# One program block for attention and experts, with the row count awaited on SyncE

## The chip, the cores and the metric

One core of one Trainium2 chip runs the whole kernel. The metric is the device time of one execution in microseconds (us); lower is better. Median of three runs before the change: 711.07 us (710.04 to 711.3). The engines are named as in the profile: PE (TensorE), DVE (VectorE), ACT (ScalarE), POOL (GpSimd), SP (SyncE). Each has its own instruction stream, and they meet only at semaphores.

## The reference

One transformer layer on `x` of shape (8, 512, 128), all in float32:

```python
x = x + attn(layernorm(x), Wq, bq, Wk, bk, Wv, bv, Wo, bo)     # 16 heads of 8, softmax over 512 keys
x = x + ffn(layernorm(x), Wr, br, W1, b1, W2, b2, gamma, beta)

def ffn(t):                                      # 8 experts, 2 for each token
    logits = t @ Wr.T + br
    top_v, top_i = top_k(logits, 2);  w = softmax(top_v)
    o_e = relu(t @ W1[e].T + b1[e]) @ W2[e].T + b2[e]
    return layernorm(t + sum_over_the_two_e(w_e * o_e)) * gamma + beta
```

The 4096 tokens give 8192 pairs of token and expert.

## The kernel before

`layer` allocates what both parts keep and calls `attention`, then `experts`. Each of them opens a program block of its own (`nc.Block()`) with one program for each engine. A block ends for all engines together: each engine drains, reports, and goes on into the next block when POOL, which collects the reports, has released it. In the trace this stands under the last line that the engine ran before, L171 between the two blocks and L944 at the end of the kernel.

**Attention** runs beats over the 8 batches. Behind each batch comes routing: normed rows with their gate and goal are put into `xrow`, POOL works out a slot in an expert's region of the DRAM table `sent` for each pair, and issues 8 row scatters (L490, 128 rows each) for each batch, 64 in all; each adds 16 to the semaphore `rows_sent`. At the end DVE writes `table`, the count of turns of each expert. SP and ACT then store 4 tails each (L299, empty lots behind the last row of an expert), every engine reads the 8 counts into registers (`count_turns`, L165), SP waits for the tails, and POOL waits for the last row scatter (L497: `pool.wait_ge(rows_sent, 16 * 2 * TILES * B)`). These are the last steps of the block.

**Experts** runs one lot of 256 rows in a turn, in loops of which the counts of the table set the length; there are 36 lots. SP loads the lot (L1016), once `lot_turned` and `goals_taken` say that the buffer is free. For the first lot DVE gives both with memsets (L1111 to L1113). PE turns the lot (L1187), ACT takes the high part `xh` (L1089), DVE the low part `xl` (L1118), PE makes the hidden layer (L1199 to L1201), ACT the relu (L1097), PE the output (L1208), DVE adds the bias from `b2b` and multiplies by the gate (L1137, L1143), and POOL scatters the results in two halves to `results` (L1060, 72 in all). Before its first turn POOL also sets two constants and issues two small stores (`unread`, L1052). ACT loads the bias `b2b` (512 KB) and `gammab` (64 KB), which the first turn's DVE work and the last norm need, on its own queue behind a wait:

```python
act.wait_ge(lot_loaded, 16)
act.dma_start(b2b[:], ...).then_inc(b2_loaded, 16)
act.dma_start(gammab[:], ...).then_inc(b2_loaded, 16)
```

When all results are stored, SP fetches them (L1031), and the second norm and the stores of `out` (L1041) end the kernel. POOL's last work is the scale and shift of the norm of the last batch (L1075).

Of the kernel before, what the change touches and what calls it, by code (L numbers as in the profile page):

```python
# [128 lines left out]
def layer(nc, x, Wq, bq, Wk, bk, Wv, bv, Wo, bo, Wr, br, W1, b1, W2, b2, gamma, beta, out):  # L129
# [5 lines left out]
    with ExitStack() as ctx:  # L135
        def sb(name, shape, dt=F32):
            return ctx.enter_context(nc.sbuf_tensor(name, shape, dt))

        kept = Kept(
            xres=sb("xres", [P, B * TILES, D]),  # L140
            xn2=sb("xn2", [P, B * TILES, D]),
            ident=sb("ident", [P, P]),
            fill=sb("fill", [P, E]),
            w1h=sb("w1h", [P, E * FC, P], F32R),
            w1l=sb("w1l", [P, E * FC, P], F32R),
            w2t=sb("w2t", [P, E * FC, D]),
            b1c=sb("b1c", [P, E * FC]),
            beta=sb("beta", [P, D]),
            table=sb("table", [P, 2 * E], I32))
        attention(nc, x, Wq, bq, Wk, bk, Wv, bv, Wo, bo, Wr, br, W1, b1, W2, beta, kept, sent, parts)  # L150
        experts(nc, gamma, b2, kept, sent, results, unread, out)


class Kept:


    def __init__(self, xres, xn2, ident, fill, w1h, w1l, w2t, b1c, beta, table):
# [11 lines left out]
def attention(nc, x, Wq, bq, Wk, bk, Wv, bv, Wo, bo, Wr, br, W1, b1, W2, beta, kept, sent, parts):  # L169
    xres, ident, fill = kept.xres, kept.ident, kept.fill  # L170
    with ExitStack() as ctx:  # L171
        def sb(name, shape, dt=F32):
            return ctx.enter_context(nc.sbuf_tensor(name, shape, dt))

        def sem(name):
            return ctx.enter_context(nc.semaphore(name))

        def psum(name, banks=1):
            return ctx.enter_context(nc.psum_tensor(name, [P, banks, 512], F32))

        qs = sb("qs", [P, QUADS, S], F32R)
        ks = sb("ks", [P, QUADS, 4, S], F32R)
        vst = sb("vst", [P, 2, TILES, H, 16])
        pt = sb("pt", [P, PT_SLOTS, 4, S])
        pvs = sb("pvs", [P, S])
        onorm = sb("onorm", [P, TILES, D])
        rden = sb("rden", [P, TILES, 4])
        mneg = sb("mneg", [P, 2, TILES * 4])
        shift_rows = sb("shift_rows", [TILES * 4, 2, P], F32R)
        xt, ot, xt2 = sb("xt", [P, 2, S]), sb("ot", [P, S]), sb("xt2", [P, S])  # L190
        high, low = sb("high", [P, 2, S], F32R), sb("low", [P, 2, S], F32R)
        stats = sb("stats", [P, TILES, 6])
        moments = sb("moments", [P, TILES, 2])
        vareps = sb("vareps", [P, TILES])
        rstd = sb("rstd", [P, TILES])
        power = sb("power", [P, TILES])
        eps = sb("eps", [P, TILES])
        zero4, minus_mean, shift = sb("zero4", [P, TILES]), sb("minus_mean", [P, TILES]), sb("shift", [P, TILES])
        minus_mean2, shift2 = sb("minus_mean2", [P, TILES]), sb("shift2", [P, TILES])

        wraw = kept.xn2[:, 0:4, :]
        borow = kept.xn2[0:1, 4, :]
        wrraw = kept.xn2[0:E, 19, :]
        b1raw = kept.xn2[0:E * FC, 18, :]
        bvb = kept.xn2[:, 5, :]

        def xn_of(b):

            at = TILES * (b if b > 0 else 2)
            return kept.xn2[:, at:at + TILES, :]  # L210

        wt = sb("wt", [P, 4, P])
        brrow = sb("brrow", [1, E])
        bcols = sb("bcols", [P, 3])
        ones = sb("ones", [1, P])
        brb = sb("brb", [P, E])
        wrt = sb("wrt", [P, E])
        xrow = sb("xrow", [P, 2, TILES, ROW])
        stats2 = sb("stats2", [P, TILES, 6])
        moments2 = sb("moments2", [P, TILES, 2])  # L220
        vareps2, rstd2 = sb("vareps2", [P, TILES]), sb("rstd2", [P, TILES])
        logits = sb("logits", [P, TILES, E])
        top = sb("top", [P, TILES, 8])
        topi = sb("topi", [P, TILES, 8], U32)
        choice = sb("choice", [P, TILES, 2])
        gap, gexp, gsum = sb("gap", [P, TILES]), sb("gexp", [P, TILES]), sb("gsum", [P, TILES])
        iota8 = sb("iota8", [P, E])
        hot = sb("hot", [P, TILES, 2, E])
        load = sb("load", [P, TILES, E])
        before = sb("before", [P, P])  # L230
        ones_sq = sb("ones_sq", [P, P])
        counts = sb("counts", [P, 2, TILES, E])
        start = sb("start", [P, TILES, E])
        place = sb("place", [P, TILES, E])
        picked = sb("picked", [P, TILES, 2, E])
        zero_e = sb("zero_e", [P, E])
        placef = sb("placef", [P, TILES, 2])
        placeu = sb("placeu", [P, TILES, 2], U32)
        goal = sb("goal", [P, 2, TILES], U32)
        step = sb("step", [P, 2, TILES], U32)  # L240
        zero = sb("zero", [P, 2, TILES], U32)
        fence = sb("fence", [P, 2, TILES], U32)
        bob = sb("bob", [P, D])
        w1raw = pt[:, 0:2].rearrange("p a g (c d) -> p (a g c) d", d=D)
        w2raw = pt[:, 2:4].rearrange("p a g f -> p (a g) f")
        origin = sb("origin", [P, E])
        tokens = sb("tokens", [P, E])
        tokens_i = sb("tokens_i", [P, E], I32)
        tail = sb("tail", [P, HALVES, ROW])

        s_psum = psum("s_psum", S_BANKS)
        st_psum = psum("st_psum", ST_BANKS)
        pv_psum = psum("pv_psum")
        side_psum = psum("side_psum")

        w_loaded, b_loaded, x0_loaded, x1_loaded, x_loaded = (
            sem(n) for n in ("w_loaded", "b_loaded", "x0_loaded", "x1_loaded", "x_loaded"))
        ident_zero, ident_ready, consts_ready, pool_consts = (
            sem(n) for n in ("ident_zero", "ident_ready", "consts_ready", "pool_consts"))
        w_turned, w_ready, bvb_ready, cols_made, cols_ready = (  # L260
            sem(n) for n in ("w_turned", "w_ready", "bvb_ready", "cols_made", "cols_ready"))
        rows_blank, pv_blank = sem("rows_blank"), sem("pv_blank")
        stats_done, moments_done, vareps_done, rstd_done, xn_done = (
            sem(n) for n in ("stats_done", "moments_done", "vareps_done", "rstd_done", "xn_done"))
        s_made, max_done, shift_in = (sem(n) for n in ("s_made", "max_done", "shift_in"))
        st_made, exp_done, pv_made, pv_copied = (sem(n) for n in ("st_made", "exp_done", "pv_made", "pv_copied"))
        rden_done, o_normed = sem("rden_done"), sem("o_normed")
        side_made, side_high, side_done = (sem(n) for n in ("side_made", "side_high", "side_done"))
        parts_stored = [sem("k_stored"), sem("q_stored")]
        kq_in = [sem(f"kq_in{c}") for c in range(QUADS)]  # L270
        xbo_done = sem("xbo_done")
        shift_done, shift2_done = sem("shift_done"), sem("shift2_done")
        w1_loaded, w2_loaded, b1_loaded, later_loaded = (
            sem(n) for n in ("w1_loaded", "w2_loaded", "b1_loaded", "later_loaded"))
        turned, w_high, w_low = (sem(n) for n in ("turned", "w_high", "w_low"))
        chain, table_ready, tails_stored, tail_ready = (
            sem(n) for n in ("chain", "table_ready", "tails_stored", "tail_ready"))
        stats2_done, moments2_done, vareps2_done, rstd2_done, xn2_done, xn2_kept = (
            sem(n) for n in ("stats2_done", "moments2_done", "vareps2_done", "rstd2_done", "xn2_done", "xn2_kept"))
        top_done, topi_done, gap_done, gexp_done = (sem(n) for n in ("top_done", "topi_done", "gap_done", "gexp_done"))  # L280
        choice_done, gsum_done, gate1_done, hot_done, load_done = (
            sem(n) for n in ("choice_done", "gsum_done", "gate1_done", "hot_done", "load_done"))
        place_step, placeu_done = sem("place_step"), sem("placeu_done")
        goal_next, goal_set, rows_sent, step_ready = (
            sem(n) for n in ("goal_next", "goal_set", "rows_sent", "step_ready"))

        block = ctx.enter_context(nc.Block())

        def weights_bank(n):

            return st_psum[:, n % ST_BANKS]
# [13 lines left out]
        def _(sp):  # L305
# [61 lines left out]
            for T in range(FIRST_BEAT, LAST_BEAT + 1):  # L367
                beat(T)
# [874 lines left out]
```

## Time and profile before

| | us |
|---|---|
| median of 3 runs | 711.07 |
| the profiled execution | 708.79 |
| its span, first to last instruction | 707.1 |
| PE, DVE, ACT, POOL busy | 591.8, 488.1, 446.4, 228.1 |

Attention and routing take the first 498 us of the span, the boundary of the blocks lies between 498 and 515 us, the lots run from 515 to 670 us, and the last norm and the stores follow. Line numbers are those of the kernel before. An engine name with a q behind it (POOLq, SPq) is the engine's sequencer, which handles waits, branches, drains and the issue of transfers.

### The profile page before, as it was taken

To read this page: it belongs to the slowest core of one execution; us is meant where nothing else is said; L and a number is where in the kernel's file an instruction comes from. 1 tells how busy PE (TensorE), PEld (TensorE's weight loads), DVE (VectorE), ACT (ScalarE), POOL (GpSimd) and SP (SyncE) were. 2 spreads that over 40 slices of the span, in tenths; PEclk is the share of its full clock that TensorE was granted. 3 is DMA by queue.
4 is the path that set the end of the run, shared out by engine and by line. 5 is a ranking of instruction groups with operands and counts; after the bars stand their busy time and mean duration, and the time that the engine had idled before them with its cause. 6 is when DMAs were issued, how large, how long until landed. Compare 5 with 4: busy or idle time off the path is not lost. (4 is left out here: it accounts for less than half of the span.)

```text
span 707.1 us, 13196 instructions
## 1 busy us (share of the span) xinstructions
PE 591.8 (84%) x3750; PEld 314.0 (44%) x3750; DVE 488.1 (69%) x1319; ACT 446.4 (63%) x945; POOL 228.1 (32%) x381
## 2 busy tenths in 40 slices
PE   2889999999999999989989999983068998999580
PEld 1633333333334334333333434332068988888530
DVE  3588989989979988988988898712024444444367
ACT  2817887977968968968877877862034454544233
POOL 6100100332323313214224114134524444444444
PEclk9959999999999999999999999996569999999886
DMA  7652032133123023024023101000321222222193
GB/s 207 221 174 68 25 91 70 33 91 92 32 86 97 26 78 113 26 68 122 25 70 108 38 25 55 1 13 20 92 72 56 69 59 65 72 59 65 55 240 104
DMA packets 54216, 54.47 MB, mean 77 GB/s; under 512 B 8286, under 2 KB 37514, under 8 KB 54164
## 3 DMA queue, kind: packets, MB, share of 16 engines
q1 hardware_dynamic: 48372, 44.19, 22.3%
q0 software_dynamic: 4416, 8.53, 3.4%
q10 hardware_dynamic: 1376, 1.13, 0.5%
q8 instruction: 24, 0.39, 0.2%
q14 instruction: 28, 0.23, 0.1%
HBM read 29.01 MB, written 24.81 MB: 76 GB/s over the span
## 5 line engine op out<-in xcount | busy, mean ns | idle before, releaser
L643 DVE TENSOR_REDUCE mneg<-s_psum 128x1 f32<-128x512 f32 x512 | 325.2, 685 | 50.4 <-PE s_psum L810 48.0
L546 ACT ACTIVATE pt<-st_psum 128x512 f32<-128x512 f32 x512 | 279.5, 598 | 78.2 <-PE st_psum L826 74.5
L810 PE MATMUL s_psum<-ks,qs 64*128 64x512 f32 x512 | 202.5, 470 | 2.7 <-DVE mneg L643 1.4
L826 PE MATMUL st_psum<-qs,ks 64*128 64x512 f32 x512 | 196.5, 460 | 6.1 <-ACT pt L546 5.3
L896 PE MATMUL pv_psum<-pt,vst 128*16 128x512 f32 x1024 | 137.6, 611 | 0.0
L810 PEld LDWEIGHTS s_psum<-ks,qs 64*128 64x128 f32 x512 | 82.2, 190 | 114.5 <-DVE mneg L643 93.4
L826 PEld LDWEIGHTS st_psum<-qs,ks 64*128 64x128 f32 x512 | 79.9, 188 | 49.1 <-ACT pt L546 38.0
L1097 ACT ACTIVATE hid<-h_psum,b1c 128x256 f32<-128x256 f32 x144 | 56.9, 473 | 66.3 <-PE h_psum L1201 66.3
L1060 POOL DMA_INDIRECT results<-res,goal_now x72 | 70.1, 974 | 82.1 <-DVE res L1143 77.5
L1208 PE MATMUL y_psum<-w2t,hid 128*128 128x128 f32 x576 | 71.6, 278 | 0.0
L490 POOL DMA_INDIRECT sent<-xrow,placeu x64 | 62.5, 977 | 18.4 <-issue 18.4
L1208 PEld LDWEIGHTS y_psum<-w2t,hid 128*128 128x128 f32 x576 | 67.9, 193 | 0.3 <-ACT hid L1097 0.2
L1141 DVE COPY goal_now<-goals 128x1 uint32 x72 | 11.1, 154 | 62.7 <-DMA results<-res,goal_now 56.8
L1199 PE MATMUL h_psum<-xh,w1h 128*128 128x256 f32 x144 | 44.1, 306 | 1.2 <-DVE xl L1118 1.2
L1187 PE MATMUL x_psum<-ident,lot 128*128 128x128 f32 x74 | 16.5, 306 | 33.9 <-DMA lot<-sent 33.9
L1201 PE MATMUL h_psum<-xh,w1l 128*128 128x256 f32 x144 | 41.0, 285 | 0.0
L1200 PE MATMUL h_psum<-xl,w1h 128*128 128x256 f32 x144 | 41.0, 285 | 0.0
L461 POOL TENSOR_TENSOR vareps<-moments,eps 128x4 f32<-128x4 f32 x8 | 1.6, 202 | 108.8 <-DVE moments L726 108.8
L1089 ACT CAST xh<-x_psum 128x256 fp32r<-128x256 f32 x37 | 13.8, 373 | 35.1 <-PE x_psum L1187 34.3
L896 PEld LDWEIGHTS pv_psum<-pt,vst 128*16 128x16 f32 x1024 | 16.9, 94 | 38.1 <-ACT pt L546 25.4
L428 POOL TENSOR_TENSOR start<-fill,zero_e 128x8 f32<-128x8 f32 x8 | 1.6, 204 | 89.0 <-DVE counts L691 89.0
L1105 ACT ACTIVATE normed<-z,shift,rstd 128x128 f32<-128x128 f32 x32 | 13.2, 482 | 26.3 <-POOL shift L1075 26.3
(162 smaller groups left out, 697.4 us busy)
## 6 DMA issues: line engine op xcount, KB each, us to landing
parts<-high SPq DMA_DIRECT2D x32, 256.0 KB, 3.0
ks<-parts SPq DMA_DIRECT2D x128, 48.0 KB
qs<-parts SPq DMA_DIRECT2D x128, 48.0 KB
lot<-sent SPq DMA_DIRECT2D x37, 132.0 KB, 2.2
parts<-low SPq DMA_DIRECT2D x16, 256.0 KB, 3.5
got<-results SPq DMA_DIRECT2D x16, 256.0 KB, 5.2
xres<-in_L_attn_x_dram SPq DMA_DIRECT2D x8, 256.0 KB, 3.6
pt<-in_L_ffn_W_dram SPq DMA_DIRECT2D x1, 2048.0 KB, 14.4
```

The lines of the kernel that those rows point to most:

```text
L490: nc.gpsimd.indirect_dma_start(out=sent, out_offset=bass.IndirectOffsetOnAxis(ap=placeu[:, j, k:k + 1], axis=0), in_=xrow[:, k, j, :], in_ ...
L546: nc.scalar.activation(pt[:, n % PT_SLOTS, (g + 2) % 4, :], st_psum[:, k % ST_BANKS, :], ACT.Exp, scale=SCALE).then_inc(exp_done, 1)
L643: nc.vector.tensor_reduce(mneg[:, (n // 4) % 2, at:at + 1], s_psum[:, k % S_BANKS, :], AX_X, ALU.max, negate=True).then_inc(max_done, 1)
L810: mm(s_psum[:, k % S_BANKS, :], qs[rows, c, P * (n % 4):P * (n % 4) + P], ks[rows, c, g, :], start=True, stop=True).then_inc(s_made, 1)
L826: mm(st_psum[:, k % ST_BANKS, :], ks[rows, c, g, P * (n % 4):P * (n % 4) + P], qs[rows, c, :], start=True, stop=True).then_inc(st_made, 1)
L896: ins = mm(pv_psum[32 * g:32 * g + 16, 0, :], vst[:, b % 2, n % 4, 4 * (q % QUADS) + g, :], pt[:, n % PT_SLOTS, g, :], start=(n % 4 == 0), ...
L1060: nc.gpsimd.indirect_dma_start(out=results, out_offset=bass.IndirectOffsetOnAxis(ap=goal_now[:, h:h + 1], axis=0), in_=res[:, h, :], in_of ...
L1097: nc.scalar.activation(hid[:, f, :], h_psum[:, f, 0:SLOTS], ACT.Relu, bias=b1c[:, FC * e + f:FC * e + f + 1]).then_inc(relu_act, 1)
L1199: mm(dst, w1h[:, k, :], xh[:], start=True, stop=False)
L1200: mm(dst, w1h[:, k, :], xl[:], start=False, stop=False)
L1201: mm(dst, w1l[:, k, :], xh[:], start=False, stop=True).then_inc(h_made, 1)
L1208: ins = mm(y_psum[:, h, 0:D], hid[:, f, P * h:P * h + P], w2t[:, FC * e + f, :], start=(f == 0), stop=(f == FC - 1))
```

## The change

Both parts now return their five programs, and `layer` puts them behind one another in a single block. Attention's SBUF and PSUM tensors are still given back before those of the experts are allocated (`until_sorted`), so the addresses are as before. Three steps change for the engines: the boundary of the blocks is gone on all five; the wait for `rows_sent` moves from the end of POOL's attention program to the start of SP's expert program; and ACT's wait for `lot_loaded` ahead of `b2b` and `gammab` is gone.

```diff
@@ layer
-        attention(nc, x, Wq, ..., kept, sent, parts)
-        experts(nc, gamma, b2, kept, sent, results, unread, out)
+        with ExitStack() as until_sorted:
+            attention_of = attention(nc, ctx, until_sorted, x, Wq, ..., kept, sent, parts)
+        experts_of = experts(nc, ctx, gamma, b2, kept, sent, results, unread, out)
+        block = ctx.enter_context(nc.Block())
+
+        @block.sync
+        def _(sp):
+            attention_of.sync(sp)
+            experts_of.sync(sp)
...
@@ attention, the end of POOL's program
             for T in range(FIRST_BEAT, LAST_BEAT + 1):
                 beat(T)
             kept.count_turns("gpsimd", pool, table_ready)
-            pool.wait_ge(rows_sent, 16 * 2 * TILES * B)
@@ experts
-        block = ctx.enter_context(nc.Block())
...
     def sync(sp):
         turns, first = counts_of("sync", sp)
+        sp.wait_ge(kept.rows_sent, 16 * 2 * TILES * B)
...
     def scalar(act):
-        act.wait_ge(lot_loaded, 16)
         act.dma_start(b2b[:], ...).then_inc(b2_loaded, 16)
         act.dma_start(gammab[:], ...).then_inc(b2_loaded, 16)
```

SP's program, from the last count that it reads to its first load of a lot. Before:

```order
L165 TENSOR_LOAD table
L165 ISA x2
L171 UNCONDITIONAL_BRANCH [waits tails_stored]
L1008 UNCONDITIONAL_BRANCH [waits barrier_Pool_Activation_PE_DVE_SP_release]
L1019 UNCONDITIONAL_BRANCH
L1019 ISA
L1016 ISA [waits goals_taken,lot_turned]
L1016 DMA lot<-sent 128x2x132
```

And after:

```order
L202 TENSOR_LOAD table
L202 ISA x2
L1046 UNCONDITIONAL_BRANCH [waits rows_sent,tails_stored]
L1046 ISA
L1043 ISA [waits goals_taken,lot_turned]
L1043 DMA lot<-sent 128x2x132
```

The two branches of the boundary are gone, and `rows_sent` joins the wait for the tails ahead of the first load.

ACT's program at the same place, from the last count to the first work on a lot. Before:

```order
L165 TENSOR_LOAD table
L165 ISA x2
L171 UNCONDITIONAL_BRANCH
L1080 UNCONDITIONAL_BRANCH [waits barrier_Pool_Activation_PE_DVE_SP_release]
L1083 DMA b2b<-in_L_ffn_b_dram 128x1024 [waits lot_loaded]
L1084 DMA gammab<-in_L_ffn_gamma_dram 128x128
L1089 CAST xh<-x_psum 128x256 [waits lot_turned]
```

And after:

```order
L202 TENSOR_LOAD table
L202 ISA x2
L1107 DMA b2b<-in_L_ffn_b_dram 128x1024
L1108 DMA gammab<-in_L_ffn_gamma_dram 128x128
L1113 CAST xh<-x_psum 128x256 [waits lot_turned]
```

The two loads follow the last count at once, and no longer wait for the first lot.

POOL's program, from the last count to its loop over the lots. Before:

```order
L165 TENSOR_LOAD table
L165 ISA x2
L171 UNCONDITIONAL_BRANCH [waits rows_sent]
L1044 UNCONDITIONAL_BRANCH [waits barrier_Pool_Activation_PE_DVE_SP_gather]
L1046 MEMSET eps 128x4
L1047 MEMSET power 128x4
L1048 MEMSET zero4b 128x4
L1052 DMA unread<-zero4b 4x1x1 [waits const_ready]
```

And after:

```order
L202 TENSOR_LOAD table
L202 ISA x2
L1072 MEMSET eps 128x4
L1073 MEMSET power 128x4
L1074 MEMSET zero4b 128x4
L1078 DMA unread<-zero4b 4x1x1 [waits const_ready]
```

POOL passes from the row scatters to the expert program without a wait and without collecting reports. Its block end behind the last norm (L944 before, L135 after) is there in both.

## Rows read from the trace of the kernel before

**Rows 1.** Busy time, granted clock and DMA by stretch; the first line names the columns.
```profile
core 0: us, PE busy (x) PEld busy (x) DVE busy (x) ACT busy (x) POOL busy (x), PEclk, DMA share, GB/s
480.00:482.00 2.00, 0.00 (x0) 0.00 (x0) 1.55 (x9) 0.00 (x0) 1.39 (x3) 1.00 0.10 34
484.00:500.00 16.00, 4.00 (x16) 3.43 (x16) 3.77 (x31) 3.47 (x8) 6.65 (x19) 0.50 0.01 4
508.00:514.00 6.00, 0.00 (x0) 0.00 (x0) 0.00 (x0) 0.00 (x0) 0.00 (x0) 0.50 0.00 0
```

**Rows 2.** Timeline, 506 to 518 us: start, duration, engine, line, operation [idle before].
```profile
506.19 0.96 POOL L490 DMA_INDIRECT sent<-xrow,placeu  x1 [0.30 <-issue]
514.40 0.06 DVE L1111 MEMSET z<- 128x1 f32 x1 [16.12 <-PEq L171]
...
517.04 0.37 ACTq L1083 DMA_DIRECT2D b2b<-in_L_ffn_b_dram  x1
...
517.06 0.69 PE L1187 MATMUL x_psum<-ident,lot 128*128 128x128 f32 x2 [23.79 <-DMA lot<-sent]
517.44 0.46 ACTq L1084 DMA_DIRECT2D gammab<-in_L_ffn_gamma_dram  x1
517.93 0.37 ACT L1089 CAST xh<-x_psum 128x256 fp32r<-128x256 f32 x1 [26.85 <-PE x_psum L1187]
```

**Rows 3.** Sequencers at the boundary (L171): count, ns min/median/max, first and last start.
```profile
L171 POOLq COMPARE_BRANCH  x1: 43/43/43, 508.6 to 508.6; - x1
L171 POOLq DRAIN  x1: 5300/5300/5300, 508.8 to 508.8; - x1
L171 ACTq DRAIN  x1: 8/8/8, 508.8 to 508.8; - x1
L171 SPq COMPARE_BRANCH  x1: 33/33/33, 509.0 to 509.0; - x1
...
L171 SPq EVENT_SEMAPHORE  x1: 17/17/17, 514.3 to 514.3; - x1
```

**Rows 4.** Chain that ended last, 505 to 530 us: start, duration, what.
```profile
514.74 2.28 DMA lot<-sent
...
521.81 0.43 PE x_psum L1187 x2
...
525.73 2.35 DMA results<-res,goal_now
...
529.67 4.06 DMA results<-res,goal_now
```

**Rows 5.** DMA issues, 517.2 to 520 us: count, KB each, us to landing.
```profile
lot<-sent SPq DMA_DIRECT2D x1, 132.0 KB, 3.3
gammab<-in_L_ffn_gamma_dram ACTq DMA_DIRECT2D x1, 64.0 KB, 3.4
```

**Rows 6.** Sequencers at the end of the kernel (L944).
```profile
L944 POOLq DRAIN  x1: 6619/6619/6619, 700.2 to 700.2; - x1
...
L944 SPq DRAIN  x1: 7/7/7, 706.3 to 706.3; - x1
```

**Rows 7.** Timeline, 668 to 707 us: POOL's last scatter and last instruction.
```profile
667.63 0.97 POOL L1060 DMA_INDIRECT results<-res,goal_now  x1 [0.90 <-DVE res L1143]
...
700.25 0.44 POOL L1075 TENSOR_TENSOR shift<-minus_mean,rstd 128x4 f32<-128x4 f32 x1
```

**Rows 8.** Sequencer of POOL at the start of the kernel (L1233).
```profile
L1233 POOLq DRAIN  x1: 187/187/187, 0.4 to 0.4; - x1
```

**Rows 9.** Groups with transfers issued by POOL: count | busy us, mean ns | idle.
```profile
L1060 POOL DMA_INDIRECT results<-res,goal_now x72 | 70.1, 974 | 82.1 <-DVE res L1143 77.5
L490 POOL DMA_INDIRECT sent<-xrow,placeu x64 | 62.5, 977 | 18.4 <-issue 18.4
...
L1052 POOL DMA_DIRECT2D unread<-zero4b x2 | 1.1, 572 | 0.4 <-POOL zero4b L1048 0.4
```

**Rows 10.** Sequencers reading the counts (L165): last start of the reads.
```profile
L165 SPq TENSOR_LOAD <-table x8: 265/279/930, 503.6 to 508.5; - x8
```

More of the change, by code:

```diff
@@ L166, in count_turns, with attention @@
                             for e in range(E)]
[L169 removed]
+def attention(nc, ctx, until_sorted, x, Wq, bq, Wk, bk, Wv, bv, Wo, bo, Wr, br, W1, b1, W2, beta, kept, sent, parts):
     xres, ident, fill = kept.xres, kept.ident, kept.fill
[L171 to L285, printed above, removed]
[L287 to L934 removed]
@@ new lines, in sb, with sem, psum @@
+    def sb(name, shape, dt=F32):
+        return until_sorted.enter_context(nc.sbuf_tensor(name, shape, dt))
+    def sem(name):
+        return ctx.enter_context(nc.semaphore(name))
+    def psum(name, banks=1):
+        return until_sorted.enter_context(nc.psum_tensor(name, [P, banks, 512], F32))
+    qs = sb("qs", [P, QUADS, S], F32R)
+    ks = sb("ks", [P, QUADS, 4, S], F32R)
+    vst = sb("vst", [P, 2, TILES, H, 16])
+    pt = sb("pt", [P, PT_SLOTS, 4, S])
+    pvs = sb("pvs", [P, S])
+    onorm = sb("onorm", [P, TILES, D])
@@ new lines, in attention @@
+    rden = sb("rden", [P, TILES, 4])
+    mneg = sb("mneg", [P, 2, TILES * 4])
+    shift_rows = sb("shift_rows", [TILES * 4, 2, P], F32R)
+    xt, ot, xt2 = sb("xt", [P, 2, S]), sb("ot", [P, S]), sb("xt2", [P, S])
+    high, low = sb("high", [P, 2, S], F32R), sb("low", [P, 2, S], F32R)
+    stats = sb("stats", [P, TILES, 6])
+    moments = sb("moments", [P, TILES, 2])
+    vareps = sb("vareps", [P, TILES])
+    rstd = sb("rstd", [P, TILES])
+    power = sb("power", [P, TILES])
+    eps = sb("eps", [P, TILES])
@@ new lines, in attention @@
+    iota8 = sb("iota8", [P, E])
+    hot = sb("hot", [P, TILES, 2, E])
+    load = sb("load", [P, TILES, E])
+    before = sb("before", [P, P])
+    ones_sq = sb("ones_sq", [P, P])
+    counts = sb("counts", [P, 2, TILES, E])
+    start = sb("start", [P, TILES, E])
+    place = sb("place", [P, TILES, E])
+    picked = sb("picked", [P, TILES, 2, E])
+    zero_e = sb("zero_e", [P, E])
+    placef = sb("placef", [P, TILES, 2])
+    placeu = sb("placeu", [P, TILES, 2], U32)
+    goal = sb("goal", [P, 2, TILES], U32)
@@ new lines, in attention @@
+    step = sb("step", [P, 2, TILES], U32)
+    zero = sb("zero", [P, 2, TILES], U32)
+    fence = sb("fence", [P, 2, TILES], U32)
+    bob = sb("bob", [P, D])
+    w1raw = pt[:, 0:2].rearrange("p a g (c d) -> p (a g c) d", d=D)
+    w2raw = pt[:, 2:4].rearrange("p a g f -> p (a g) f")
+    origin = sb("origin", [P, E])
+    tokens = sb("tokens", [P, E])
+    tokens_i = sb("tokens_i", [P, E], I32)
+    tail = sb("tail", [P, HALVES, ROW])
+    s_psum = psum("s_psum", S_BANKS)
+    st_psum = psum("st_psum", ST_BANKS)
@@ new lines, in attention @@
+    pv_psum = psum("pv_psum")
+    side_psum = psum("side_psum")
+    w_loaded, b_loaded, x0_loaded, x1_loaded, x_loaded = (
+        sem(n) for n in ("w_loaded", "b_loaded", "x0_loaded", "x1_loaded", "x_loaded"))
+    ident_zero, ident_ready, consts_ready, pool_consts = (
+        sem(n) for n in ("ident_zero", "ident_ready", "consts_ready", "pool_consts"))
+    w_turned, w_ready, bvb_ready, cols_made, cols_ready = (
+        sem(n) for n in ("w_turned", "w_ready", "bvb_ready", "cols_made", "cols_ready"))
@@ new lines, in attention @@
+    parts_stored = [sem("k_stored"), sem("q_stored")]
+    kq_in = [sem(f"kq_in{c}") for c in range(QUADS)]
+    xbo_done = sem("xbo_done")
+    shift_done, shift2_done = sem("shift_done"), sem("shift2_done")
+    w1_loaded, w2_loaded, b1_loaded, later_loaded = (
+        sem(n) for n in ("w1_loaded", "w2_loaded", "b1_loaded", "later_loaded"))
+    turned, w_high, w_low = (sem(n) for n in ("turned", "w_high", "w_low"))
+    chain, table_ready, tails_stored, tail_ready = (
+        sem(n) for n in ("chain", "table_ready", "tails_stored", "tail_ready"))
@@ new lines, in attention, with weights_bank, store_tails @@
+    goal_next, goal_set, step_ready = (sem(n) for n in ("goal_next", "goal_set", "step_ready"))
+    rows_sent = kept.rows_sent
+    def weights_bank(n):
+        return st_psum[:, n % ST_BANKS]
+    def store_tails(eng, first):
+        eng.wait_ge(table_ready, 1)
+        eng.wait_ge(tail_ready, 2)
+        for e in range(first, E, 2):
+            free = eng.value_load(kept.table[0:1, E + e:E + e + 1], min_val=e * REGION, max_val=e * REGION + N)
+            eng.dma_start(sent[ds(free, SLOTS), :].rearrange("(h p) c -> p h c", p=P), tail[:])\
+                .then_inc(tails_stored, 16)
@@ new lines, in beat @@
+                    ins = nc.scalar.activation(xn_of(b)[:, j:j + 1, :], xres[:, tiles(b, j, 1), :], ACT.Identity,
+                                               bias=shift[:, j:j + 1], scale=rstd[:, j:j + 1])
+                ins.then_inc(xn_done, 1)
+            if (b := once(T, 29)) is not None:
+                if b > 0:
+                    act.wait_ge(rows_sent, 16 * 2 * TILES * b)
+                else:
+                    act.wait_ge(step_ready, 2)
+                act.wait_ge(shift2_done, b + 1)
+                for j in range(TILES):
+                    ins = nc.scalar.activation(xrow[:, 0, j:j + 1, 0:D], xres[:, tiles(b, j, 1), :],
+                                               ACT.Identity, bias=shift2[:, j:j + 1], scale=rstd2[:, j:j + 1])
+                ins.then_inc(xn2_done, 1)
@@ new lines, in beat @@
+            if (b := once(T, 30)) is not None:
+                act.wait_ge(xn2_done, b + 1)
+                nc.scalar.copy(xrow[:, 1, :, 0:D], xrow[:, 0, :, 0:D])
+                nc.scalar.copy(kept.xn2[:, tiles(b), :], xrow[:, 0, :, 0:D]).then_inc(xn2_kept, 1)
+            for n in expert_weights(T):
+                act.wait_ge(turned, n + 1)
+                src = weights_bank(n).rearrange("p (c d) -> p c d", c=FC)
+                dst = kept.w1h if n < E else kept.w2t
+                at = FC * (n % E)
+                nc.scalar.copy(dst[:, at:at + FC, :], src).then_inc(w_high, 1)
```

1604 lines of the change are left out of this document (814 added, 790 removed).

## Prediction

> **What bounds the kernel now.** I read the busy time by stretch first, then the sequencers at the boundary of the blocks, then the chain of waits on either side of it. Between 508 and 514 us nothing runs: five engines at 0.00 and a DMA share of 0.00 [rows 1]. DVE stands still for 16.12 us in front of its first memset of the experts, and what ends that is the boundary [rows 2]. The sequencers name the cause. ACT is through its own drain at 508.8 and SP passes its wait for the tails at 509.0; POOL passes its wait for `rows_sent` at 508.6, then drains from 508.8 for 5.30 us, and only behind that, at 514.3, are the others released [rows 3]. SP issues the first lot at 514.74; the lot lands 2.28 us later and the first result scatter goes out at 525.73 [rows 4]. From there on the lots run at the pace of the scatters, and the change touches nothing in them. So the place to price is the path of SP's first load, and beside it everything that POOL's drain did.
>
> The kernel ends at a second drain of POOL, and that matters as much. It starts at 700.2 and takes 6.619 us, to 706.82, while SP, which waits for the stores, is done at 706.3 [rows 6]. POOL's drain is the last thing to end, by 0.5 us.
>
> **The change part by part.**
>
> *The boundary goes.* SP is free behind its wait for the tails at 509.0 plus 0.03, its last count being read from 508.5 on [rows 3, 10]. From the release at 514.3 to the load's issue at 514.74 lies 0.4 us of register work and waits, which stays. DVE's memsets, which this load waits for as well, now follow DVE's own counts and stand ready. So the first load is issued at 509.45 in place of 514.74, 5.3 us sooner. ACT's own drain took 8 ns [rows 3] and gives nothing.
>
> *The wait on SP.* Behind it on SP's queue stand all loads of lots, and behind these all five engines. The last row scatter is issued at 506.19 [rows 2], and POOL saw the count complete at 508.6 [rows 3]; SP comes to the wait at 509.05 at the earliest. I cost it at nothing, its cover being SP's eight reads of the counts; were these gone, 508.6 would be the floor.
>
> *The loads of ACT.* ACT now issues `b2b` at 508.85 and `gammab` at 509.25, straight behind its counts, where it had issued them at 517.04 and 517.44, behind the first lot. They move 576 KB beside the first lot in place of the second. The second lot, issued 0.9 us behind `b2b`, took 3.3 us to land [rows 5], the first, alone, 2.28 [rows 4]. The ends: 2.28 if they do not meet; and if the lot gets nothing until `gammab` has landed, 3.4 us after its issue at 509.25, that is 512.65, it lands 2.28 behind that, at 514.95. I take 3.3, the row with the same two transfers and nearly the same distance: landing at 512.75 in place of 517.02, 4.27 us sooner. The second lot loses its neighbour, but PE came to it at 521.81 straight behind other matmuls and had not waited [rows 4], so that gives nothing. One small gain: PE had turned the first lot at 517.75, and ACT, still issuing `gammab` until 517.90, began its cast at 517.93 [rows 2]. With ACT free the cast starts some 0.15 us sooner. Together 4.4 us; the ends are 5.4 and 2.2.
>
> *The lots.* They move 4.4 us forward as a whole. PE's clock stays as it was: granted 1.00 (2.4 GHz) at 480 to 482 us, 0.50 (1.2 GHz) from 484 on [rows 1]. It had fallen long ahead of the part of the wait that is cut, so the first lot's matmuls run at the low level in both. One scatter took 4.06 us where its neighbour took 2.35 [rows 4]; such a stray can vanish or come twice, so the lots carry plus or minus 1.7 us.
>
> *POOL's drain.* What was it doing? Nothing was in flight, so it did not wait for transfers. Three drains of POOL can be set side by side. At the start, with no transfer issued, 187 ns [rows 8]. At the boundary, behind 64 row scatters [rows 9], 5.30 us. At the end, behind 72 result scatters and 2 small stores since the boundary [rows 9], 6.619 us from 700.2, but POOL's last instruction still ran until 700.25 + 0.44 = 700.69 [rows 7]; the drain proper is 706.82 - 700.69 = 6.13 us. Now divide: 5.30 / 64 = 82.8 ns, 6.13 / 74 = 82.8 ns, and near nothing for none. Two numbers could agree by chance, but I take it that POOL, when it drains, works through every transfer that it issued since the last drain. Then the drain at the boundary is not saved. The only drain left stands behind 64 + 72 + 2 = 138 transfers: 138 x 82.8 ns = 11.43 us, 5.3 us more than before, at the very end, with no cover, since POOL was already last.
>
> The Trainium skill, "VectorE: DVE Perf Modes", section "The DRAIN you can't avoid", speaks of the drains around a kernel as a constant of about 12 ns on all five engines. ACT's 8 ns at the boundary agrees, POOL's 5.30 us does not [rows 3].
>
> *The sum, against the span of the profiled execution.* POOL's last instruction ends at 700.69 - 4.4 = 696.29; drain to 707.72; the 0.28 us from there to the end of the span as before: 708.0 against 707.1, so +0.9 us. The profiled execution took 708.79 us, 1.7 over its span, and lies 2.28 under the median of the runs, 711.07. I carry the difference over: 711.07 + 0.9 = 712.0 us.
>
> **The rivals.**
>
> *A drain of fixed size.* If any use of scatters makes the drain cost its 5 to 6 us, it is paid once and the boundary is a pure saving: -4.4 us, 706.7; by the ends of the first load 705.7 to 708.9, the strays apart. For it: 5.30 and 6.13 are of one size. Against it: the ratio to the counts is the same to a part in a hundred. A drain that stops counting at some number would lie between.
>
> *The first lot behind `b2b` and `gammab`.* The slower side: the place is the first load, the price its late end above, a landing at 514.95 and a gain of only 2.2 us, against the 5.3 us given back at the end: +3.1, 714.2 us. It ends slower than the bound of the measurement once the gain at the front is under 5.3 - 1.4 = 3.9 us, that is, once the lot takes 3.8 us or more to land. For it: `b2b` has a lead of only 0.6 us, not 0.9. Against it: two queues shared in the case of the second lot, 3.3 us.
>
> *The rows are not there.* The change does not do what it says, if POOL at 514.1 was still busy with its scatters, so that `rows_sent` stood complete only then: SP would wait as before, and only ACT's early loads would show, -0.4 us at most, 710.7. Against it: POOL passed the very wait at 508.6, no transfer moved after 508, and the drain at the end came 32 us behind the last scatter, issued at 667.63 [rows 7]. [...]
>
> **How the numbers follow.** A drain that grows with the transfers: 0.60. Fixed drain: 0.27. First lot late as well: 0.08. Rows not there: 0.05. A measurement of this kernel can tell about 0.2%, 1.4 us, from no change. The first case spreads with the landing of the lot (5.4 to 3.4 us of gain, so -0.1 to +1.9) and the strays: I put 0.28 of it over +1.4, 0.01 under -1.4. Faster: 0.27 + 0.01 = 0.28. Slower: 0.60 x 0.28 + 0.08 = 0.25. Within: 0.47. The forecast is the likeliest case, 712.0, with a range of its own of 710.6 to 713.2. The range of eight in ten has to reach into the fixed drain, to 705.9, and leaves out the late lot and the outer strays: 705.9 to 713.2, which holds about 0.60 x 0.93 + 0.27 x 0.85 + 0.05 = 0.84.
>
> **What would show it.** In the profile after: no engine waits at the boundary; SP's first load issues near 509.5 and lands near 512.8; the first result scatter near 521.3; POOL's last instruction near 696.3; one drain of POOL at the end, of about 11.4 us (11.9 with its wait for the last instruction), ending over 2 us behind SP's drain. A drain of 6 us there makes me wrong, with 4.4 us gained. A lot landing after 513.3 shifts the sum up. A pause inside the lots that the profile before does not have, on POOL, would mean that the transfers are worked through there.

## The result, and the profile after

The changed kernel takes 708.02 us (median of 5 runs, 706.99 to 708.16) against 711.07 us for the kernel before: a ratio of 0.9961, 95% interval [0.9946, 0.9977], 3.05 us faster (1.6 to 3.8). In a second set of more runs (e1 below) the ratio was 0.9974 [0.9959, 0.9989]. The forecast was 712.0 us, a little slower; the time lies inside its range, on the side of the rival with the fixed drain.

The attention ahead of the boundary is the same code in both and still varies from one execution to the next. So I count from the start of DVE's write of the count table (L777 before, L806 after), called T here. T was 498.02 us in the profiled execution before and 499.44 after; over all the runs of this study it lay between 497.9 and 501.3, and much of that spread is there already at the first row scatter (154.77 to 158.34). T before and after, and the last result scatter after:

```profile
498.02 0.25 DVE L777 CAST table<-fill 128x8 int32<-128x8 f32 x1
```

```profile
499.44 0.25 DVE L806 CAST table<-fill 128x8 int32<-128x8 f32 x1
...
666.75 0.97 POOL L1086 DMA_INDIRECT results<-res,goal_now  x1 [0.91 <-DVE res L1166]
```

Times in us:

| | before | after | difference |
|---|---|---|---|
| issue of the first lot's load, behind T | 16.72 | 11.36 | -5.36 |
| PE's first turn of a lot, behind T | 19.04 | 15.09 | -3.95 |
| ACT's first cast, behind T | 19.91 | 15.82 | -4.09 |
| first result scatter, behind T | 27.71 | 23.73 | -3.98 |
| first to last result scatter | 141.90 | 143.58 | +1.68 |
| last result scatter to the end of the span | 39.47 | 39.25 | -0.22 |

The last three differences make -2.52; with T, +1.42, that is the -1.1 us between the spans (707.1 and 706.0).

**The boundary is gone, the first load is early, and it lands slowly.** The timeline after, 505 to 516 us (start, duration, engine, line, operation [idle before]); it answers to [rows 2]:

```profile
506.77 0.06 DVE L1134 MEMSET z<- 128x1 f32 x1 [7.09 <-issue]
...
507.59 0.96 POOL L522 DMA_INDIRECT sent<-xrow,placeu  x1 [0.31 <-issue]
...
510.16 0.37 ACTq L1107 DMA_DIRECT2D b2b<-in_L_ffn_b_dram  x1
510.56 0.46 ACTq L1108 DMA_DIRECT2D gammab<-in_L_ffn_gamma_dram  x1
...
514.53 0.69 PE L1209 MATMUL x_psum<-ident,lot 128*128 128x128 f32 x2 [19.84 <-DMA lot<-sent]
515.26 0.37 ACT L1113 CAST xh<-x_psum 128x256 fp32r<-128x256 f32 x1 [22.75 <-PE x_psum L1209]
```

DVE's memset is out long before anybody needs it, and `b2b` and `gammab` go out ahead of the lot. SP reads its last count at 509.8, is through with it at 510.3 and begins the register work for the lot at 510.4 (count, ns min/median/max, first and last start), which answers to [rows 10]. The chain of waits then has the lot, which answers to [rows 4]:

```profile
L202 SPq TENSOR_LOAD <-table x8: 261/270/903, 505.0 to 509.8; - x8
L202 SPq SEQ_ASSERT  x8: 18/18/18, 505.8 to 510.3; - x8
```

```profile
L1046 SPq MOVE  x8: 29/29/38, 510.4 to 639.9; - x8
```

```profile
510.80 3.69 DMA lot<-sent
514.53 0.70 PE x_psum L1209 x2
...
523.17 2.35 DMA results<-res,goal_now
...
621.44 2.10 issue
```

The lot takes 3.69 us where it had taken 2.28. The last line is new: 2.10 us in which nothing that the profile shows is waited for, in the middle of the lots. Ahead of the other scatters in this part of the chain that piece is 0.49 us long.

**A pause of POOL inside the lots.** POOL's timeline around it, the 49th, 50th and 51st result scatters:

```profile
620.02 0.97 POOL L1086 DMA_INDIRECT results<-res,goal_now  x1 [0.91 <-DVE res L1166]
623.76 0.98 POOL L1086 DMA_INDIRECT results<-res,goal_now  x1 [2.77 <-DVE res L1166]
625.04 0.97 POOL L1086 DMA_INDIRECT results<-res,goal_now  x1 [0.30 <-issue]
```

POOL stands idle for 2.77 us; before the eight scatters ahead of it 0.9 to 1.2 us. The releaser named, DVE's `res`, had ended at 621.3; POOL was the late one, since the next scatter was ready and followed at once (0.30). Scatters of the same half follow each other every 3.95 us; here it is 5.6, so 1.65 us are lost. The next of that half comes 3.73 us later, so some 0.2 us are regained and about 1.4 us stay lost: 13.32 us for the three intervals around the pause, against 11.86 for the same three in the kernel before.

**The drain at the end is as long as before.** The sequencers at the end (L135), which answer to [rows 6]:

```profile
L135 POOLq DRAIN  x1: 6624/6624/6624, 699.1 to 699.1; - x1
...
L135 SPq DRAIN  x1: 13/13/13, 705.2 to 705.2; - x1
```

It took 6.624 us; it had been 6.619, and 11.9 was forecast.

### The profile page after: what moved, and what is told of

It reads as the page before. It is cut to its first block, busy times and chain, and to the rows that moved or that the text cites. A ratio compares the mean times of both kernels' runs of the same rounds, so it can differ in the third digit from the quotient of the medians.

```text
span 706.0 us, 13184 instructions
## 1 busy us (share of the span) xinstructions
PE 594.4 (84%) x3750; PEld 316.8 (45%) x3750; DVE 488.2 (69%) x1319; ACT 446.1 (63%) x945; POOL 227.4 (32%) x381
## 4 chain that ended last, share of the span: by engine, by line
PE 42%; DVE 21%; DMA 14%; issue 8%; ACT 8%; POOL 3%; SPq 2%; POOLq 1%; DVEq 1%; ACTq 0%
DMA results<-res,goal_now 13%; PE pv_psum L924 11%; DVE mneg L672 10%; PE st_psum L854 9%; PE s_psum L838 8%; ACT pt L576 3%; PE side_psum L860 2%; PE side_psum L886 2%; PE side_psum L880 2%; ACT xrow L605 2%; ACT xn L594 2%; DVE res L1166 2%; DVE low L679 1%; PE side_psum L903 1%; POOL sent L522 1%
```

## Experiments

The first four ran together, with the kernel before beside them (17 runs, median 710.35 us). Two theories stood against each other on the pause: (A) POOL keeps something for every transfer that it issued, only a drain empties it, and when it is full POOL has to stop; (B) the pause belongs to the place in POOL's program or to the moment.

### e1: the kernel after, unchanged

> The changed kernel once more, with no edit. In its first trace POOL paused for 2.10 us in the loop of the lots, ahead of the 50th result scatter, a pause that the kernel before does not have; the last drain of POOL took 6.62 us. Theory A, the pause belongs to POOL's transfers (64 row scatters, 2 small stores and 49 result scatters stand behind it with no drain between): the same pause again ahead of the 50th scatter, the drain again 6.6 us, the time 3 us under the kernel before. Theory B, the pause is a stray: it is gone or elsewhere, and the time is 4 to 5 us under the kernel before.

708.16 us, ratio 0.9974 [0.9959, 0.9989]. The pause stands before the 50th scatter again, the drain at the end is 6.622 us, the lot lands in 3.76 us, the first scatter comes 23.76 us behind T. First to last scatter was 144.55 us: with strays it varies by about 1 us.

### e2: ACT's wait for the first lot put back

```diff
     def scalar(act):
+        act.wait_ge(lot_loaded, 16)
         act.dma_start(b2b[:], ...
```

> The changed kernel with one step undone: ACT waits for the first lot again before it loads b2b and gammab. If the two loads cost the first lot what the traces say (landing 3.69 us after its issue with them, 2.28 alone in the kernel before), the lot lands about 2.3 us after its issue and the first result scatter goes out some 1.2 us sooner, counted from the write of the table of counts: the time falls about 1.2 us under the changed kernel. If the loads only fill a gap, no change.

706.62 us, ratio 0.9943 [0.9931, 0.9955]. The chain of waits of e2, and behind it that of e1, at the first lot:

```profile
511.23 2.26 DMA lot<-sent
```

```profile
510.41 3.76 DMA lot<-sent
```

The lot alone lands in 2.26 us as before the change. The first scatter comes 21.91 us behind T, 1.85 sooner than in e1, where I had looked for 1.2: the first cast is 1.29 us sooner, by the landing, and the other 0.56 lie between the first cast and the first scatter. There PE was busy without a break from 1 us behind the cast on, and its granted clock rose from 0.50 to 1.00 (1.2 to 2.4 GHz) 4.7 us behind the cast in e2 and 6.8 us behind it in e1 and the kernel after. The pause is still before the 50th scatter.

### e3: a drain of POOL at the end of attention

```diff
         kept.count_turns("gpsimd", pool, table_ready)
+        nc.gpsimd.drain()
```

> The changed kernel with one drain more on POOL, behind its last row scatter, for which no other engine waits; POOL has no work there until the first result scatter. Theory A (a drain sets POOL's store of transfers back, and the pause in the lots is that store running full): this drain takes about 5.3 us beside the start of the lots, the pause ahead of the 50th result scatter is gone, and the time is about 1.6 us under the changed kernel. Theory B (the pause is one of code, or a stray): the pause stays, and the time is that of the changed kernel.

706.88 us, ratio 0.9955 [0.9939, 0.9972]. No pause: first to last scatter 142.04 us. By the median it is 1.3 us under e1, where 1.6 was expected; the two intervals overlap, so the trace and not the time shows that the pause is gone. The drain is paid in full, but beside the lot's load and the first matmuls, where POOL has nothing to do: the first scatter stays at 23.95. The drain at the end does not grow shorter.

```profile
L529 POOLq DRAIN  x1: 5505/5505/5505, 508.5 to 508.5; - x1
```

### e4: both

The edits of e2 and e3 together.

> Both of the last two edits in one kernel: POOL's drain beside the start of the lots, and ACT's wait for the first lot. If both effects are there and add, about 2.8 us under the changed kernel and near 6 us under the kernel before; if only the loads of ACT count, 1.2 us under the changed kernel; if neither, no change.

705.42 us, ratio 0.9938 [0.992, 0.9957]; first scatter 21.52 us behind T, 141.22 us of lots without a pause. It beats the kernel before by 4.4 us (0.62%), where I had looked for nearly 6, and the changed kernel's 708.16 us of the same set by 2.7, as expected.

### e5 and e6: the kernel before again, and with an empty block more

```diff
         attention(nc, x, ...)
+        with nc.Block() as spare:        # five engines, each `pass`
+            ...
         experts(nc, gamma, ...)
```

> The kernel before once more, with no edit: how far two executions of one kernel lie apart up to the write of the table of counts (498.02 us in the first trace, 499.44 in the trace of the changed kernel, whose code up to there is the same). If that stretch varies by itself, it comes nearer to 499.4 here; if the change moved it, it is 498.0 again. No pause of POOL in the lots in either case.

> The kernel before with one boundary more: an empty block between attention and experts. POOL drains twice in a row, the second time with no transfer issued in between. My forecast (82.8 ns for each transfer since the last drain): the second drain takes near 0, the kernel 0.3 us longer. A drain of fixed size: the second takes 5.3 us as well, the kernel some 5.5 us longer.

Neither has the pause. T is 499.37 in e5 against 498.02 in the first trace of the same kernel, so that stretch varies by itself. The single executions, 709.72 us for e5 and 709.32 for e6, are too few to price a boundary; the traces are counted from T. In e6 the first load is issued 17.36 us behind T, 0.64 and 0.76 later than in the kernel before and e5 (16.72 and 16.60). The sequencer rows of e6 at the first and at the second boundary:

```profile
L191 POOLq DRAIN  x1: 5300/5300/5300, 509.9 to 509.9; - x1
```

```profile
L151 POOLq DRAIN  x1: 176/176/176, 515.7 to 515.7; - x1
```

By this pair a boundary as such costs some 0.7 us, so most of the 5.3 are POOL's drain, and a drain with nothing issued since the last one takes 0.18 us. I had forecast 0.3 us for the boundary.

### e7: eight more row scatters

```diff
                             in_=xrow[:, k, j, :], in_offset=None).then_inc(rows_sent, 16)
+                        if b == 0:
+                            nc.gpsimd.indirect_dma_start(out=spare, ...).then_inc(rows_sent, 16)
...
```

The waits for `rows_sent` on ACT and SP are raised by these eight.

> The changed kernel with 8 row scatters more, behind batch 0, into a spare table that nobody reads; rows_sent counts them too. POOL has the time for them there. Theory A (POOL's store of transfers runs full at a number of them): the pause comes 8 result scatters sooner, ahead of the 42nd. Theory B (the pause is one of the place in the code or of the clock): ahead of the 50th as before, or elsewhere, but not 8 sooner.

The pause now stands before the 42nd result scatter, exactly eight sooner: 72 + 2 + 41 = 115 transfers before it, as 64 + 2 + 49 = 115 in the kernel after. It is a little longer (3.00 us idle, against 2.77):

```profile
602.73 0.97 POOL L1091 DMA_INDIRECT results<-res,goal_now  x1 [0.91 <-DVE res L1171]
606.70 0.98 POOL L1091 DMA_INDIRECT results<-res,goal_now  x1 [3.00 <-DVE res L1171]
```

The drain at the end took 6.621 us again, though 146 transfers were issued:

```profile
L136 POOLq DRAIN  x1: 6621/6621/6621, 699.4 to 699.4; - x1
```

### e8: 40 small memsets more in POOL's program

```diff
+        for n in range(40):
+            nc.gpsimd.memset(pad[:, n:n + 1], 0.0)
```

> The changed kernel with 40 small memsets more near the start of POOL's program, into a tile of their own: all later code of POOL stands 40 instructions further on, and no transfer is added. Theory A: the pause stays ahead of the 50th result scatter. Theory B, place in the code: it moves to another turn or is gone.

The pause stays before the 50th scatter (2.74 us idle). With e7, theory B falls: it is the count of transfers. (708.0 us for e7 and 709.52 for e8, single executions.)

### e9: the drain behind the first batch only

```diff
                             in_=xrow[:, k, j, :], in_offset=None).then_inc(rows_sent, 16)
+                if b == 0:
+                    nc.gpsimd.drain()
```

> The kernel after, with one drain of POOL behind the first batch's eight row scatters (transfers since the last drain: 8, where the boundary had 64). Theory A, a store of transfers that only a drain empties, and that POOL has to empty itself at about the 115th transfer since the last one: 8 transfers are gone, 56 + 2 + 57 make 115, so the pause of some 1.6 us stands before the 58th result scatter, not before the 50th. Theory B, a pause tied to the 50th result scatter or to a time: it stays before the 50th. For the drain's own length: if it grows with the transfers by 82.8 ns it takes some 0.7 to 0.9 us; if it has one size as soon as there was a transfer, 5 to 7 us; the end's drain is 6.62 us by the second and over 10 us by the first.

The pause moved to the place named: before the 58th scatter (56 + 2 + 57 = 115), and shorter, 2.45 us idle, 1.91 of it as "issue" in the chain of waits, against 2.10 in the kernel after and 2.28 in e7:

```profile
635.93 0.97 POOL L1088 DMA_INDIRECT results<-res,goal_now  x1 [0.90 <-DVE res L1168]
639.35 0.97 POOL L1088 DMA_INDIRECT results<-res,goal_now  x1 [2.45 <-DVE res L1168]
```

On the drain's length I had both theories wrong. The rows of the drain behind the first batch and of the one at the end:

```profile
L526 POOLq DRAIN  x1: 12834/12834/12834, 158.9 to 158.9; - x1
```

```profile
L135 POOLq DRAIN  x1: 6624/6624/6624, 699.2 to 699.2; - x1
```

The record of the first is 12.834 us; it opens at 158.9, while POOL still had seven scatters to issue, up to 168.12, so the drain itself took 3.6 us: more than eight transfers at 82.8 ns (0.66), less than a fixed 5 to 7. The last scatter had not landed yet (the same step takes 2.3 us to land in e12); no run separates the landing from the drain's own work here. The drain at the end was 6.624 us, not over 10, though 130 transfers stood behind it since the first one; this I had put on the side of a drain of one size. It also fits a pause that clears the 56 row scatters and leaves 74, and e12 decides between the two. 708.25 us in a single execution.

### e10: only the wait moved to SP, two blocks

```diff
-            pool.wait_ge(rows_sent, 16 * 2 * TILES * B)
...
             turns, first = counts_of("sync", sp)
+            sp.wait_ge(kept.rows_sent, 16 * 2 * TILES * B)
```

> The kernel before, with both blocks and ACT's wait kept, in which only the wait for the count of row scatters moves from POOL to SP behind the boundary. It tells whether POOL's drain also stands for the landing of the scatters. If the drain is a fixed 5.3 us of work from where it starts, it starts some 1.2 us sooner, as soon as POOL has its counts, and the release and the first lot's load come up to 1.2 us sooner: 15.5 us behind the write of the count table in place of 16.6 to 16.7. If it waits for landing and then does its work, its record is longer by as much and the release stays where it was (16.6). No pause inside the lots by either.

The drain's record opens just before the end of POOL's last scatter, and the lot is issued 15.09 us behind T, 1.5 sooner than in e5. (709.23 us in a single execution.) The timeline, the sequencer and the chain of e10:

```profile
507.65 0.96 POOL L491 DMA_INDIRECT sent<-xrow,placeu  x1 [0.30 <-issue]
```

```profile
L172 POOLq DRAIN  x1: 5515/5515/5515, 508.4 to 508.4; - x1
```

```profile
514.58 2.27 DMA lot<-sent
```

The scatter ends at 508.61, the drain at 508.4 + 5.515 = 513.92: 5.31 us, the length of [rows 3], although the scatter was still landing: in the kernel before, the count was complete 2.4 us behind the start of the last scatter [rows 2, 3], which would be 510.05 here. So with 64 transfers kept the drain is work of POOL, and the landing hides beside it.

### e11: only ACT's wait gone, two blocks

```diff
     def scalar(act):
-            act.wait_ge(lot_loaded, 16)
```

> The kernel before with its two blocks and all drains, in which only ACT's wait for the first lot is gone. The first lot is issued as before, 16.6 to 16.7 us behind the write of the count table, but shares its way with the two loads of ACT: it lands 3.5 to 3.8 us after its issue in place of 2.28, and the first result scatter comes 1 to 1.9 us later than before, 28.6 to 29.5 us behind the write of the table. By the rival, that the late landing in the kernel after is due to the missing boundary and not to ACT's loads, it lands in 2.3 us and the first scatter stays at 27.6. No pause inside the lots by either.

```profile
517.63 3.91 DMA lot<-sent
```

3.91 us, with the boundary in place: the late landing is due to ACT's loads. The first scatter comes at 28.29, 0.6 us later than before and not 1 to 1.9: PE came 1.5 us later, but the clock rose 4.1 us behind the cast in place of 5.6, and 0.8 us were made good between the cast and the scatter. (713.95 us in a single execution, in which T stood at 501.07.)

### e12: the drain behind the fourth batch, and ACT's wait

The edit of e9 with `b == 3`, and that of e2.

> The kernel after with ACT's wait for the first lot again, and the drain of POOL not at the end of attention but behind the fourth batch's row scatters, 32 transfers before it, 32 + 2 + 72 = 106 behind it. By theory A 106 stay under the 115 or so at which POOL paused: no pause inside the lots, 141 to 142 us from the first to the last result scatter, and a time as with the drain at the end of attention and the same wait, 0.9938 of the kernel before [0.992, 0.9957], some 705.5 us. By theory B, that it needs a drain right ahead of the lots, the pause before the 50th is there and the ratio is that of ACT's wait alone or worse (0.9943 to 0.996). If POOL's drain in the middle of attention, some 5 us, has no cover there, the write of the count table comes up to 5 us later than 498 to 500.5 us.

705.85 us, ratio 0.9939 [0.9917, 0.996]; no pause, 141.91 us of lots, T at 497.89. But its drain at the end is not that of the others:

```profile
694.00 0.44 POOL L1103 TENSOR_TENSOR shift<-minus_mean,rstd 128x4 f32<-128x4 f32 x1
```

```profile
L135 POOLq DRAIN  x1: 9236/9236/9236, 694.0 to 694.0; - x1
```

From the end of the last instruction, 694.44, to 703.2 are 8.8 us. That drain stands behind 32 + 2 + 72 = 106 transfers: 83 ns each. The forecast's law holds at 106, and a drain of one size falls. SP was through its own drain at 700.1, so here 3.1 us of POOL's drain stand at the very end. That I had not priced when I expected the time of the drain at the end of attention, so the ratio came out right by luck. Counted from T, the profiled execution of e12 takes 205.5 us to the end of the span and that of e4 202.1; but T was 2.6 us sooner in e12, a lead that was there at the first row scatter (154.91 against 157.51), long before the drain.

The drain behind the fourth batch did not delay the write of the table. It ended 3.9 us behind the end of the last scatter before it (328.89), more than 32 transfers at 82.8 ns (2.65):

```profile
L526 POOLq DRAIN  x1: 14166/14166/14166, 318.6 to 318.6; - x1
```

### e13: a third drain, behind the last result scatter

The edits of e4, and

```diff
+        nc.gpsimd.drain()
         for b in range(B):
             scale(b)
```

> The kernel after with ACT's wait for the first lot, a drain of POOL at the end of attention (64 transfers before it) and a third one behind the last result scatter (74 before it), where POOL has nothing to do for some 10 us until the first batch's moments are there. If a drain costs 82.8 ns for each transfer still kept, the third takes 6.1 us beside the fetch of the results and costs nothing, and the one at the end has none left: under 0.7 us with its wait for the last instruction, in place of 6.62; SP is then the last to end. The run with the first two of these alone ended 0.5 to 0.6 us behind SP's drain, so the span is 0.5 us shorter and the ratio near 0.993. By a drain of one fixed size the last still takes over 5 us and the ratio stays at 0.9938.

```profile
665.41 0.97 POOL L1087 DMA_INDIRECT results<-res,goal_now  x1 [0.91 <-DVE res L1169]
677.33 0.20 POOL L1096 TENSOR_TENSOR vareps<-moments,eps 128x4 f32<-128x4 f32 x1 [10.94 <-DVE moments L1187]
...
698.81 0.44 POOL L1102 TENSOR_TENSOR shift<-minus_mean,rstd 128x4 f32<-128x4 f32 x1
```

```profile
L1104 POOLq DRAIN  x1: 7182/7182/7182, 665.3 to 665.3; - x1
```

```profile
L135 POOLq DRAIN  x1: 556/556/556, 698.8 to 698.8; - x1
...
L135 SPq DRAIN  x1: 12/12/12, 704.9 to 704.9; - x1
```

The third drain ends at 672.48, 6.1 us behind the scatter's end (74 transfers, 82 to 83 ns each), well before POOL is needed at 677.33. The one at the end has nothing left: 0.1 us behind the last instruction. SP is now the last to end. 707.02 us (702.91 to 707.33), ratio 0.9933 [0.9905, 0.9961]; the half microsecond that this can gain over e4's 0.9938 is too small for the runs to show.

### e14: two plain stores behind the fourth batch

```diff
+                if b == 3:
+                    for h in range(HALVES):
+                        pool.dma_start(spare[h:h + 1, :], zero4[0:1, :]).then_inc(spare_stored, 16)
...
+        pool.wait_ge(spare_stored, 16 * HALVES)
         kept.count_turns("gpsimd", pool, table_ready)
```

> The kernel after, with two small plain stores of POOL behind the fourth batch's row scatters (140 transfers since the start in place of 138). 64 + 2 + 2 + 47 make 115, so the pause stands before the 48th result scatter. What does the pause clear? So far it left 74 for the last drain whatever number of row scatters came before (56, 64 or 72), that is, the two stores and 72 result scatters. If it clears up to the first plain store, it clears 32 here: a pause of some 1.35 us by its issue part (1.91, 2.10, 2.28 us were seen for 56, 64, 72 cleared, 23 ns each), and the last drain works through 108: 108 x 82.8 ns + 0.49 = 9.4 us. If it clears the row scatters as such, it is 2.1 us again and the last drain is 6.6 to 6.8 us.

The pause came before the 49th scatter, behind 64 + 4 + 48 = 116 transfers, and not before the 48th, so by these counts a plain store fills less than a scatter. It was shorter, 1.82 us idle where 0.9 is usual before that half, and the drain at the end was that of e12 to the nanosecond:

```profile
617.21 0.97 POOL L1092 DMA_INDIRECT results<-res,goal_now  x1 [1.12 <-DVE res L1172]
619.99 1.00 POOL L1092 DMA_INDIRECT results<-res,goal_now  x1 [1.82 <-DVE goal_now L1170]
```

```profile
L136 POOLq DRAIN  x1: 9236/9236/9236, 698.1 to 698.1; - x1
```

So 106 of 140 were left: the pause had cleared 34, which are by their number the first 32 row scatters and the two plain stores behind them, not all 64 row scatters. By this it clears from the oldest on and stops at the first plain stores, which in the kernel after are the two of `unread` behind all 64. Why it stops there no run tells, nor whether the stores themselves are cleared: by the counts they are in e14 and are not in the kernel after, a difference of two transfers, 0.16 us. (709.68 us in a single execution.)

## Why the prediction was wrong, point by point

**The first load's issue: right.** 5.36 us sooner behind T, 5.3 forecast. **The wait on SP: right.** SP is through its counts at 510.3 and at its next register work at 510.4, so nothing held it at the wait, and the load is issued at 510.80; in the runs that share this front the issue stood at 11.32 to 11.47 us behind T. e10 shows the other use of the move: with two blocks it alone brings the first load 1.5 us forward, since POOL's drain starts sooner.

**The loads of ACT: mechanism right, size off.** I took 3.3 us for the landing, from the second lot [rows 5]; it was 3.69, 3.76 in e1 and 3.91 in e11. (The late end of the range, 512.65 + 2.28, is 514.93 and not 514.95; nothing hangs on it.) In the kernel after the lot follows `b2b` by 0.64 us, not by 0.9, and the DMA share of the window behind the issue is this (busy time by engine, then granted clock, DMA share, GB/s):

```profile
511.00:512.00 1.00, 0.00 (x0) 0.00 (x0) 0.00 (x0) 0.00 (x0) 0.00 (x0) 0.50 0.74 262
512.00:513.00 1.00, 0.00 (x0) 0.00 (x0) 0.00 (x0) 0.00 (x0) 0.00 (x0) 0.50 0.93 279
513.00:514.00 1.00, 0.00 (x0) 0.00 (x0) 0.00 (x0) 0.00 (x0) 0.00 (x0) 0.50 0.61 179
```

In the kernel before, the first lot was under way in this window, with a share of 0.23 and 0.43:

```profile
515.00:516.00 1.00, 0.00 (x0) 0.00 (x0) 0.00 (x0) 0.00 (x0) 0.77 (x2) 0.50 0.23 36
516.00:517.00 1.00, 0.00 (x0) 0.00 (x0) 0.00 (x0) 0.00 (x0) 0.37 (x1) 0.50 0.43 108
```

The Trainium skill, "DMA: Bandwidth & Descriptors", section "Issuing engines are not separate DMA queues", says that transfers of different issuing engines interleave on the same 16 DMA engines; e2 and e11 agree, with 2.26 us alone and 3.91 us beside. The front's gain was 4.0 us, 4.4 forecast.

**The lots.** The strays stayed inside plus or minus 1.7. What was not in the sum is the pause, about 1.4 us in all.

**POOL's drain: this is the step that failed.** The forecast put 138 transfers times 82.8 ns at the very end, 5.3 us more. The price of a transfer was right: the runs give 5.31 us for 64 (e10), 6.1 for 74 (e13), 8.8 for 106 (e12) and 0.1 to 0.18 for none (e13, e6), that is 82 to 83 ns each. So the drain is not of fixed size, and that rival is wrong too, although by chance the time came out on its side. Wrong was that nothing but a drain clears what POOL keeps. At 115 transfers POOL stops inside the lots and, by the length of the drain that is left, clears the oldest, here all 64 row scatters. Each costs it far less there than in a drain: 56, 64 and 72 of them made the pause's part in the chain 1.91, 2.10 and 2.28 us long, 23 ns each. That leaves 74 for the end, the number of the kernel before, and so the same 6.62 us. In place of 5.3 us given back at the end, about 1.4 us are given back in the middle. The prediction named this sign, a pause on POOL inside the lots, but gave it no price and no chance; "a drain that stops counting at some number would lie between" was as near as it came.

The Trainium skill's constant of about 12 ns ("VectorE: DVE Perf Modes", section "The DRAIN you can't avoid") is stated of the drains that the runtime puts before and behind a program; the drains here are the program's own, at the ends of its blocks or inside them, and the page gives no figure for these. SP's 7 to 13 ns are of that size; POOL's had from 0.1 to 8.8 us of work.

**The sum with the measured terms:** -4.0 at the front, +1.4 for the pause, nothing at the end: -2.6, 708.5 us; measured 708.02. The other 0.5 us are of the size of the strays and of T, which the profiled pair can't separate.

## What to carry to other kernels

A drain of POOL behind many scatters is work, here some 83 ns for each transfer still kept; put it where POOL is idle (e3, e13) rather than take it away, or the debt can fall due in the middle of a loop, as it did here at the 115th transfer. When two numbers fit a law, ask what happens beyond the range in which they were measured: 64 and 74 said nothing about 138. And a load that is freed by a change starts beside others that were freed with it; here one wait put back on ACT (e2) was worth some 1.5 us by the medians of e1 and e2.

## What the runs showed of the hardware that was not expected

- POOL behaves as if it kept something for each of its transfers until a drain: it stops by itself when 115 are kept (113 scatters of 128 rows and 2 small stores; 112 and 4 in e14). The stop took 1.8 to 3.0 us of idle time and cleared from the oldest up to the first plain stores.
- A drain of POOL costs 82 to 83 ns for each transfer kept (64 to 106 measured), the landing of the last ones beside it; 0.1 to 0.18 us with none. Behind 8 and 32 transfers, in the midst of attention, it took 3.6 and 3.9 us (e9, e12), more than this law gives; that is left open.
- From the first cast to the first scatter the same code took 7.0 to 7.9 us: the granted clock rose from 0.50 to 1.00 between 3.9 (e13) and 7.0 us (e10) behind the cast, and where it rose sooner the stretch was shorter (6.97 us in e13, 7.90 in e10).
